# Layer norm on shifted token rows, no masked half in first tiles, and feed-forward chunks of 5 + 5 with one joint chunk

## The edit

- The shifted rows of X are copied by DMA into a buffer `H` of four tiles, three copies a tile; mean, variance and normalization are taken there per tile (VectorE statistics, GpSimd's power), and the turned tile gets gain and bias on ScalarE as it is kept. The products for mean and variance, the square, the root and the reciprocal go. `turn_x` comes one iteration later, and tiles 5, 6 and 7 are turned behind chunks 2, 4 and 5 of the first group.
- In the first tile the masked half of the keys is left out of scores, masking, exponentials, transposes and the products with V.
- The 684 padded channels are cut into five chunks of 128 with a gate and a value product, and one joint chunk whose product holds the last 44 values and the last 44 gates. Loads of the second matrix and the bias are cut into pieces for it.

```diff
+    def pieces(ch):
+
+        first, last = ch * P, min(ch * P + P, HC * HCW)
+        while first < last:
+            rows = min(last, (first // HCW + 1) * HCW) - first
+            yield first - ch * P, first // HCW, first % HCW, rows
+            first += rows
+
+    W2_LOADS = sum(len(list(pieces(ch))) for ch in range(HC))
+    HR = 4
...
+                    first = w["w1"][bass.ds(layer, 1)].rearrange("l p a (t b) c -> (l p) a t (b c)", t=2)
+                    sp.dma_start(w1[:], first).then_inc(b_loaded.sem, 16)
+                    for t in range(2):
+                        sp.dma_start(w1_last[:, :, t * GATE_AT:t * GATE_AT + REST], first[:, :, t, WIDE * P:HC * HCW]).then_inc(b_loaded.sem, 16)
+                    second = w["w2"][bass.ds(layer, 1)].rearrange("l p a b -> (l p) a b")
+                    for ch in range(HC):
+                        for row, part, first_row, rows in pieces(ch):
+                            sp.dma_start(w2[row:row + rows, ch, :], second[first_row:first_row + rows, part, :]).then_inc(b_loaded.sem, 16)
+                    sp.dma_start(ln[:], w["lln"][bass.ds(layer, 1)].rearrange("l p a -> (l p) a")).then_inc(b_loaded.sem, 16)
...
+                for layer in range(DEPTH):
+                    for t in range(2):
+                        for ch in range(HC):
+                            at_row = GATE_AT * t * (ch // WIDE)
+                            for row, part, first_row, rows in pieces(ch):
+                                sp.dma_start(b1[at_row + row:at_row + row + rows, layer, t, ch:ch + 1],
+                                             w["lb1"][layer, first_row:first_row + rows, t * HC + part:t * HC + part + 1], allow_slow_non_contiguous=True).then_inc(b1_loaded, 16)
...
-                        sp.wait_ge(y_done.sem, y_done.now(i, N - 1))
+                        for n in range(N):
+                            sp.wait_ge(x1_ready.sem, x1_ready.now(i, n))
+                            if n >= HR:
+                                sp.wait_ge(x1_turned.sem, x1_turned.now(i, n - HR))
+                            before = X[P - 1:P, n - 1, P:D] if n else KT[0:1, 0, 0, :]
+                            sp.dma_start(H[0:1, n % HR, P:D], before).then_inc(h_loaded[n % 2].sem, 16)
+                            sp.dma_start(H[1:P, n % HR, P:D], X[0:P - 1, n, P:D]).then_inc(h_loaded[n % 2].sem, 16)
+                            sp.dma_start(H[:, n % HR, 0:P], X[:, n, 0:P]).then_inc(h_loaded[n % 2].sem, 16)
                         load_a((l + 1) % DEPTH)
...
+                    def inverse_deviation(n):
+
+                        gp.wait_ge(h_stats.sem, h_stats.now(i, n))
+                        gp.tensor_tensor(hrs[:, n, 0:1], hmv[:, n, 1:2], eps[:, 0:1], ALU.add).then_inc(h_sum.sem, 1)
+                        gp.wait_ge(h_sum.sem, h_sum.now(i, n))
+                        gp.tensor_tensor(hrs[:, n, 1:2], hrs[:, n, 0:1], mhalf[:, 0:1], ALU.pow).then_inc(hrs_ready.sem, 1)
...
+                                first = r * 512 + h // 2 * 2 * P + (P if n == 0 else 0)
+                                ins = pe.matmul(SC[:, first:r * 512 + (h // 2 + 1) * 2 * P], QT[rows, pair, :],
+                                                KT[rows, pair, max(n, 1):n + 2, :].rearrange("p a n -> p (a n)"), start=True, stop=True)
...
+                                if n == 0 and m == 0:
+                                    pe.sem_inc(done.sem, 1)
+                                    continue
...
-                            at(x1_ready, n)
-
-                            if n + 2 < N:
-                                at(v_kept, n + 2)
+                            at(h_normed, n)
+
+                            if n + 3 < N:
+                                at(v_kept, n + 3)
                             else:
-                                at(xtb_ready, n - 1)
+                                at(hn_ready, n - 1)
                             for k in range(DC):
-                                ins = pe.transpose(VB[:, k * P:(k + 1) * P], X[:, n, k * P:(k + 1) * P], ident[:])
+                                ins = pe.transpose(VB[:, k * P:(k + 1) * P], H[:, n % HR, k * P:(k + 1) * P], ident[:])
                             ins.then_inc(x1_turned.sem, 1)
-
-                        def sums(q, src, ready, done, dst):
-                            at(*ready)
-                            for k in range(DC):
-                                ins = pe.matmul(dst, mean_of[:], src(k), start=(k == 0), stop=(k == DC - 1))
-                            ins.then_inc(done.sem, 1)
...
-                        def mean(q):
-                            at(qk_read, N - 1) if q == 0 else at(ot_ready, U - 1)
-                            sums(q, lambda k: XTB[:, k, q * GW:(q + 1) * GW], (xtb_ready, (q + 1) * S - 1), mean_done, MEAN[q])
-
-                        def variance(q):
-                            sums(q, lambda k: SQ[:, k, :], (hsq_done, q), var_done, VAR[q])
 
                         def gate_value(q, ch):
                             a = (QK, SC)[ch % 2]
                             j = q * HC + ch
...
+                            if ch == WIDE:
+                                rows = GATE_AT + REST
+                                for k in range(DC):
+                                    ins = pe.matmul(a[0:rows, 0:GW], w1_last[:, k, 0:rows], HN[:, k, q * GW:(q + 1) * GW], start=(k == 0), stop=(k == DC - 1))
...
-                        turn_x(N - 2)
                         gate_value(0, 1)
                         project(N - 1)
                         gate_value(0, 2)
-                        turn_x(N - 1)
+                        turn_x(N - 3)
 
 
                         for q in range(NG):
                             for ch in range(HC):
                                 if q or ch > 2:
                                     gate_value(q, ch)
-                                if ch == 3 and q + 1 < NG:
-                                    mean(q + 1)
-                                if ch == 4 and q + 1 < NG:
-                                    variance(q + 1)
+                                if ch > 3 and q == 0:
+                                    turn_x(N - 6 + ch)
                                 if ch in (1, 3) and q and l == 0:
...
-                            keep_turned(XTB, 1, n, xtb_ready.sem)
-
-                        def hsquares(q):
-                            at(hm_ready, q)
-                            a.activation(SQ[:], HM[:], ACT.Square).then_inc(hsq_done.sem, 1)
-
-                        def deviation(q):
-                            at(var_done, q)
-                            a.activation(rv[:, 0, :], VAR[q], ACT.Sqrt, bias=eps[:, 0:1]).then_inc(rv_ready.sem, 1)
+                            for k in range(DC):
+                                ins = a.activation(HN[:, k, n * P:(n + 1) * P], VB[:, k * P:(k + 1) * P], ACT.Identity,
+                                                   scale=ln[:, k:k + 1], bias=ln[:, DC + k:DC + k + 1])
+                            ins.then_inc(hn_ready.sem, 1)
...
+                                rows, above = (slice(0, P), slice(0, P)) if ch < WIDE else (slice(GATE_AT, GATE_AT + REST), slice(0, REST))
+                                a.activation(GE[above, ch % 2, :], (QK, SC)[ch % 2][rows, 0:GW], ACT.Gelu, bias=b1[rows, l, 1, ch:ch + 1]).then_inc(ge_ready.sem, 1)
...
+                            skip = 0 if n else P
                             for h in range(UH):
-                                ins = v.tensor_tensor_reduce(SM[:, g % 2, h, :], SC[:, h % 2 * 512 + h // 2 * 2 * P:h % 2 * 512 + (h // 2 + 1) * 2 * P],
-                                                             mask[:, min(n, 1), :], rn[:, n % 2, u * UH + h, 0:1], 3e38, ALU.add, ALU.min,
+                                ins = v.tensor_tensor_reduce(SM[:, g % 2, h, skip:], SC[:, h % 2 * 512 + h // 2 * 2 * P + skip:h % 2 * 512 + (h // 2 + 1) * 2 * P],
+                                                             mask[:, min(n, 1), skip:], rn[:, n % 2, u * UH + h, 0:1], 3e38, ALU.add, ALU.min,
                                                              nm[:, g, h:h + 1])
...
-                        def centre(q):
-                            at(mean_done, q)
-                            v.tensor_tensor(HM[:], XTB[:, :, q * GW:(q + 1) * GW], MEAN[q].unsqueeze(1).to_broadcast([P, DC, GW]),
-                                            ALU.subtract).then_inc(hm_ready.sem, 1)
-
-                        def deviations(q):
-                            at(rv_ready, q)
-                            v.reciprocal(rv[:, 1, :], rv[:, 0, :]).then_inc(*dve.mark())
-
-                        def normalize(q):
+
+                        def h_parts(n):
+                            at(h_loaded[n % 2], n // 2 * 3 + 2)
+                            v.bn_stats(hst[:, n, :], H[:, n % HR, :]).then_inc(*dve.mark())
+
+                        def h_whole(n):
                             v.wait_ge(dve.sem, dve.last(b))
```

(80 more changed lines are left out.)

104 lines of the change are left out of this document (51 added, 53 removed).

## The computation

```python
def shift_token(t):
    t1, t2 = jnp.split(t, 2, axis=-1)
    t2 = jnp.pad(t2, ((0, 0), (1, 0), (0, 0)))[:, :-1]
    return jnp.concatenate([t1, t2], axis=-1)

def _layer(x, wqkv, qs, ksc, wo, lg, lb, w1, b1, w2, b2):
    h = shift_token(x)
    q, k, v = heads(split(h @ wqkv, 3))
    q, k = rotary_xpos(l2norm(q) * qs, l2norm(k) * ksc)
    o = local_attention(q, k, v)      # a window sees itself and the one before it
    x = x + o @ wo
    h = shift_token(x)
    mu, var = h.mean(-1, keepdims=True), h.var(-1, keepdims=True)
    h = (h - mu) / jnp.sqrt(var + 1e-05) * lg + lb
    a, g = jnp.split(h @ w1 + b1, 2, axis=-1)
    return x + (a * jax.nn.gelu(g, approximate=False)) @ w2 + b2
```

## The kernel as it stood

| | |
|---|---|
| time, median of 3 (range) | 3224.56 us (3221.59 to 3226.11) |
| profiled execution: time / span | 3221.51 us / 3219.4 us |
| granted clock, mean | 0.973 |
| TensorE products busy | 3020.5 us (94%) |
| VectorE busy | 1804.0 us (56%) |
| ScalarE busy | 1531.4 us (48%) |
| GpSimd busy | 634.3 us (20%) |

### One profiled run, no edit

How to read it: one execution, slowest core, us unless ns; L and a number is a source line. 1 busy time by engine, 2 the same in 40 slices (tenths; PEclk the granted TensorE clock), 3 DMA queues, 4 the chain that set the end, 5 groups by cost and what they waited for, 6 DMA issues and landing times.

```text
span 3219.4 us, 53978 instructions
## 1 busy us (share of the span) xinstructions
PE 3020.5 (94%) x18504; PEld 1968.9 (61%) x18505; DVE 1804.0 (56%) x4813; ACT 1531.4 (48%) x4128; POOL 634.3 (20%) x766
## 2 busy tenths in 40 slices
PE   8979999996999979999699999999999999999998
PEld 4557777774566657777465565655656556565564
DVE  5546666662222247777564654745647456474564
ACT  5546666661111126666364462644626446264461
POOL 5511221110000023332130220302203022030220
PEclk9989999998999989999899999999999999999999
DMA  4482332311000021110301002010020100201001
GB/s 130 122 261 60 100 100 64 112 38 40 23 21 21 18 54 36 40 40 20 105 1 41 29 3 79 4 41 29 1 70 14 41 29 1 70 14 41 29 1 69
DMA packets 121682, 162.07 MB, mean 50 GB/s; under 512 B 22978, under 2 KB 109354, under 8 KB 117196
## 3 DMA queue, kind: packets, MB, share of 16 engines
q1 hardware_dynamic: 116620, 140.20, 14.4%
q0 software_dynamic: 4800, 18.49, 1.7%
HBM read 103.95 MB, written 54.71 MB: 49 GB/s over the span
## 4 chain that ended last, share of the span: by engine, by line
PE 26%; DVE 14%; issue 9%; ACT 1%; DVEq 0%; DMA 0%; POOL 0%; SPq 0%; ACTq 0%; POOLq 0%
PE s_QK L2244 6%; PE s_T L2254 5%; PE s_SC L2244 5%; DVE s_SBE L2596 4%; PE s_QK L2127 2%; DVE s_ss L2517 2%; DVE s_RQ L2580 2%; DVE s_M L2526 2%; DVE s_M L2522 2%; PE s_T L2205 2%; PE s_SC L2161 1%; PE s_OB L2192 1%; PE s_VB L2139 1%; PE s_OB L2222 1%; DVE s_rv L2632 1%
## 5 line engine op out<-in xcount | busy, mean ns | idle before, releaser
L2596 DVE CUSTOM_DVE_ANT_0 s_SBE<-s_SC,s_mask,s_rn 128x256 f32<-128x256 f32 x512 | 216.5, 477 | 257.5 <-issue 243.9
L2061 POOL TENSOR_TENSOR s_rn<-s_ssm,s_mhalf 128x16 f32<-128x16 f32 x64 | 185.5, 2899 | 586.5 <-DVE s_ssm L2518 586.5
L2390 ACT ACTIVATE s_SBE<-s_SBE,s_nm 128x256 f32<-128x256 f32 x512 | 255.1, 504 | 62.3 <-DVE s_nm L2596 62.2
L1688 ACT ACTIVATE s_E<-s_SC,s_mn 128x154 f32<-128x154 f32 x512 | 194.0, 391 | 138.2 <-DVE s_mn L1735 138.2
L2127 PE MATMUL s_QK<-s_wqkv,s_XTA 128*128 128x512 f32 x512 | 254.3, 624 | 5.3 <-DVE s_M L2526 5.3
L1246 PE MATMUL s_A<-gate_up,s_XT 128*128 x560 | 254.8, 598 | 2.8 <-ACT s_XT L1299 2.8
L2068 POOL TENSOR_TENSOR s_RD<-s_rden,s_ones 128x256 f32<-128x256 f32 x128 | 116.8, 913 | 565.9 <-DVE s_rden L2603 565.9
L943 ACT ACTIVATE s_E<-s_E,s_pm 128x1178 f32<-128x1178 f32 x128 | 162.4, 1270 | 46.4 <-DVE s_pm L1069 46.4
L1305 ACT ACTIVATE s_SG<-s_A 128x512 f32<-128x512 f32 x70 | 41.8, 597 | 296.2 <-PE s_A L1246 296.2
L838 PE MATMUL s_T<-ident,s_E 128*128 128x128 f32 (+1 forms) x1280 | 178.3, 278 | 1.5 <-ACT s_E L943 1.1
L1316 DVE COPY s_HT<-s_T 128x512 f32<-128x512 f32 x70 | 48.4, 691 | 222.9 <-PE s_T L1261 222.9
(11 more groups left out here) (331 smaller groups left out, 6537.2 us busy)
## 6 DMA issues: line engine op xcount, KB each, us to landing
scratch_regions<-s_zero SPq DMA_DIRECT2D x32, 516.0 KB, 6.1
s_w<-in_w SPq DMA_DIRECT2D x9, 1368.0 KB
s_wqkv<-in_wqkv SPq DMA_DIRECT2D x8, 1536.0 KB, 6.6
s_X<-in_x SPq DMA_DIRECT2D x64, 128.0 KB, 2.7
gate_up<-in_gate_up SPq DMA_DIRECT2D x8, 1024.0 KB, 19.2
scratch_x<-s_X SPq DMA_DIRECT2D x64, 128.0 KB, 2.1
s_w<-in_w SPq DMA_DIRECT2D x9, 684.0 KB
s_wo<-in_wo SPq DMA_DIRECT2D x9, 512.0 KB, 7.2
```

The source lines that it names most:

```text
L1688: a.activation(E[:, g % 2, k, i * NCTX:(i + 1) * NCTX], SC[g % 2][:, k, i * NCTX:(i + 1) * NCTX], ACT.Exp, scale=-1.0, bias=mn[:, g % 2, 2 ...
L2061: gp.tensor_tensor(rn[:, n % 2, :, :].rearrange("p h a -> p (h a)"), ssm[:], mhalf[:], ALU.pow).then_inc(rn_ready.sem, 1)
L2390: ins = a.activation(E[:, g % 2, h, :], SM[:, g % 2, h, :], ACT.Exp, scale=-1.0, bias=nm[:, g, h:h + 1], accum_out=den[:, g, h:h + 1])
L2596: ins = v.tensor_tensor_reduce(SM[:, g % 2, h, :], SC[:, h % 2 * 512 + h // 2 * 2 * P:h % 2 * 512 + (h // 2 + 1) * 2 * P], mask[:, min(n, ...
```

## Expected

TensorE was taken as the bound, busy from end to end in the feed-forward; 3224.6 - 83 (mean, variance, sixth chunk) - 26 - 10 (first tile) + 8 (copies, loads) + 26 (stall) = 3140 us. Predicted: 3138 us, 3110 to 3170 us.

## Measured

The kernel now needs 1.4% less time.

The changed kernel takes 3179.47 us (median of 4, 3177.2 to 3179.84) against 3225.34 us (median of 4) of the kernel before on the same chip: a ratio of 0.9858, 95% interval 0.9841 to 0.9875, faster by 1.4%. Forecast were 3138 us, 3110 to 3170 us. The direction was right; the gain is 46 us and not 87.

The account below looks back on a forecast made before the run.

Parts of the forecast that it names:

- Products of mean and variance, 55 us taken off the time: Feed-forward: four mean or variance products per pass go, each holding TensorE 1.72 us, saving 6.9 us a pass.
- Half of the sixth chunk, 27.5 us: Feed-forward: the joint sixth chunk needs half a chunk's products, saving 1.72 us in each of two groups, 3.4 us a pass.
- First tile: 26 us of products and 10 us of waiting: Attention, first tile: half of scores, transposes and V products go, 26 us; shorter exponentials may save 10 us more of waiting.
- The stall at tile 7, 6 to 7 us in four passes, 26 us: Second layers: VectorE's 12 us of work before normalizing tile 7 stalls TensorE, which has 5 us of work; 26 us added.
- 8 us for the copies and longer loads: Added cost per tile of three DMA copies, one statistic and one normalization, plus longer loads at the start: 8 us.

## Looking back

### Why the prediction was right in direction and too large in size

The kernel got faster by 46 us, where 87 were forecast, because TensorE's products of mean and variance and half of the sixth chunk's went from places where TensorE's own work set the pace, and because ScalarE's loads of the root table, for which TensorE had waited, went with them. Put back alone, the joint chunk's half cost 17 us, the four pairs of products for mean and variance 10 us and the table loads at the end of the attention 17 us. The gain fell short because the work taken from the first tile and the mean taken from tile 6 only turned into waiting and into a lower clock: in the traces, tiles 0 and 1 of the attention took 2.5 us more where 36 less were forecast, and tile 6 (from its product of values to that of tile 7) 14.1 us more where 13.8 less were; the rest of a pass did better than forecast by 24 us, two thirds of that in tile 7. A new stall of TensorE ahead of tile 7 takes 28 us more (measured by moving VectorE's additions and statistics behind it), but the forecast had it.

- **Products of mean and variance, 55 us taken off the time.** Half right. In the first group of the feed-forward of a first layer two of them are worth 3.1 us of the 3.4 reckoned, and in a second layer they vanish in the stall, which the sum had in it. The two in the attention tiles were reckoned at 27.5 us and gave 1 us net: the one at the end of tile 6 was worth 13.5 us, but the one within tile 6 had filled a wait. Without it TensorE waits 2.02 us instead of 0.7 for the keys of tile 7, the clock falls, and tile 6 takes 15.4 us instead of 13.7. With that one product back alone as dead work the kernel took 3170.0 us, 7 us less than the change.
- **Half of the sixth chunk, 27.5 us.** Right: the chunks of the second group took 13.7 us less over the 8 passes, where 13.8 were forecast. In the first group the half was worth 5.6 us of 6.9 in first layers and nothing in second layers, where the stall takes it in.
- **First tile: 26 us of products and 10 us of waiting.** This is the step that failed, and most of the missing gain is its miss. With the masked half put back alone the kernel took 3173.9 us, no more than the change. The prediction took a feed-forward in which TensorE is busy from end to end as the rule for all of the pass. In tiles 0 and 1 it isn't: VectorE's chain of sum, rotation, scaling and masking, and ScalarE's copies behind it, release the keys. In a second layer the scores of tile 2 began 31.8 us into the pass before and 31.4 us after, and TensorE's wait for them rose from 0.5 to 1.5 us; with the half put back it was 0.5 us again. The size of the products was not far off: scores, transposes and products with V lost 21 us of busy time in these two tiles. That they lost only 11 us in all is due to tile 6, where those that are left ran 11 us longer at the low clock. The 10 us of shorter waiting were a guess from no row: the wait for the exponentials of the first tile was 2.01 us before and 2.09 us after.
- **The stall at tile 7, 6 to 7 us in four passes, 26 us.** Right in mechanism and size: 5.87 us of waiting and 1.5 us of half clock behind it, four times; 28 us by the experiment. VectorE's work from the gating of chunk 3 to the normalized tile 7, reckoned at about 12 us, took 11.
- **8 us for the copies and longer loads.** Not shown as a cost: the passes start 3.9 us later in this trace and the end is 2 us longer, but in kernels with the same code ahead of the passes the start varied from 1.4 to 4.8 us. VectorE waited 72.9 us in all for the copies of the shifted rows, off the path: tiles 2 to 5 take 1.8 us less than before, and of the 64 turns of a tile only the four behind the stall waited for its normalization.
- **Left out: ScalarE's tables.** The root needed its table and the exponential its own again, 1.28 us each, right ahead of the last exponentials of a pass. With one root put back alone the kernel took 3193.1 us, 17 us more: TensorE's wait for exponentials rose from 20.4 to 31.7 us. The row of idle time before the transposes, 31.1 us for ScalarE, stood ahead of the prediction and was not followed to its cause. That the forecast wasn't further off is luck: what the tables gave covered a part of the two misses, and the first group of the first layers met its forecast (24.1 us against 20.6) with their help: put back alone, its products cost 18.1 us there and the tables 7.2. The Trainium skill, "ScalarE: Activation LUTs", section "What ACT_TABLE_LOAD costs", states a load of about 1283 ns, and the trace agrees with it: 1283 ns. It adds a drain that makes a switch 2.66 us; here the exponential started 0.02 us behind the end of the load (2318.03 + 1.28 to 2319.33), so the measurement decides for 1.28 us.

What stays open: how much of the 17, 10 and 28 us is shared between them, as they were measured one at a time on the changed kernel, and the stall hides a part of the first two; what the table loads for the root of the second group, in the middle of the chunks, had cost; and some 4 us of the 30 by which tile 7 got shorter, as the variance (13.5 us) and the tables (12.1 us) don't fill them.

### What to carry to other kernels

Ask of each piece of work that is taken off the busiest engine whether it filled a wait: if the next instruction is released by another engine, removing the work gives nothing, and can cost time when the clock falls in the longer wait. A stretch that is 100% busy speaks for itself alone; look at the same engine's waits in each stretch where the change acts. Follow each large wait to its cause too: one that the change happens to remove, as the table loads here, is a gain that a sum of removed work doesn't have. And when a step of a chain moves behind another engine's bulk work, as the normalization of tile 7 did, move the bulk work behind it: that was worth 28 us here.

### What the runs showed of the hardware

- TensorE's clock mostly fell to 1.2 GHz behind waits of 0.33 and 2.02 us in tile 6, in 31 of 40 passes of the five kernels that have them: the products with V took 1.64 us against 1.09, and granted clocks of 0.85 and 0.80 stand in the windows. With 1.72 us of dead products there and a wait of at most 0.88 us it stayed at 1.00 in 16 of 16 passes. The Trainium skill, "TensorE: Matmul & The Clock Gate", section "HAM oscillation — how this bites in real kernels", describes an engine that goes cold in the waits between bursts and pays for it in the next burst; the traces agree, though the waits of its example are 3 to 5 us long and the one here 2.02 us. Here the dead products paid for themselves (15.4 to 13.9 us per tile 6).
- GpSimd was slower while VectorE added. In the kernel after, the sum and the power of one value a partition took GpSimd 0.19 and 0.56 us for 56 of the 64 tiles, and 1.1 and 1.54 us for the 8 for which VectorE was adding 128x1024 elements at the same time. With these additions moved away they took 0.19 and 0.55 to 0.56 us for all 64. By what way the one engine holds up the other wasn't tested, and the durations of GpSimd in a trace are rough.
